# A graph network's attention step rebuilt around slots of one row range each

**Trace summary.** How to read it: one execution, slowest core, us unless ns; L and a number is a source line. 1 busy time by engine, 2 the same in 40 slices (tenths; PEclk the granted TensorE clock), 3 DMA queues, 4 the chain that set the end, 5 groups by cost and what they waited for, 6 DMA issues and landing times. The chain is left out here.

```text
span 10094.1 us, 230796 instructions
## 1 busy us (share of the span) xinstructions
PE 7613.1 (75%) x57684; PEld 6217.2 (62%) x57685; DVE 6541.7 (65%) x21964; ACT 4780.6 (47%) x15313; POOL 6825.2 (68%) x7080
## 2 busy tenths in 40 slices
PE   5889888888688988888588899888836444444443
PEld 2677777776377777777457777777733333333332
DVE  4788888887688888888768888888873222222223
ACT  1666666666366666666446666666622000000000
POOL 1777777776177777777437777777723777777775
PEclk5999999999599999999869999999977555555555
DMA  2222222224122222222312222222235111111114
GB/s 77 54 54 54 54 54 54 54 54 45 37 54 54 54 54 54 54 54 54 31 51 54 54 54 54 54 54 54 54 32 216 27 27 27 27 27 27 27 27 31
DMA packets 585005, 511.12 MB, mean 51 GB/s; under 512 B 411554, under 2 KB 459149, under 8 KB 584798
## 3 DMA queue, kind: packets, MB, share of 16 engines
q0 software_dynamic: 226272, 406.06, 20.5%
q1 hardware_dynamic: 342890, 99.33, 4.1%
q10 hardware_dynamic: 15764, 4.80, 0.2%
HBM read 430.45 MB, written 79.16 MB: 50 GB/s over the span
## 5 line engine op out<-in xcount | busy, mean ns | idle before, releaser
L694 POOL DMA_INDIRECT xs<-table,rec_in x5280 | 5025.2, 952 | 2243.8 <-issue 1567.8
L1258 POOL DMA_INDIRECT rows<-rel_table,rec_r x1760 | 1770.4, 1006 | 699.1 <-issue 531.1
L1343 PE MATMUL bank<-rows,hot_r 128*128 128x64 f32 x3520 | 1140.1, 444 | 1196.5 <-DMA rows<-rel_table,rec_r 624.7
L884 ACT ACTIVATE msg<-xs,msg 128x64 f32<-128x64 f32 x7920 | 2019.0, 338 | 0.0
L1029 DVE SCALAR_TENSOR_TENSOR acc<-acc,corr,bank 128x65 f32 x5280 | 1335.6, 277 | 827.6 <-issue 697.0
L987 DVE TENSOR_REDUCE tmax<-bank 128x2 f32<-128x512 f32 x2640 | 1804.7, 684 | 1.1 <-issue 1.1
L1343 PEld LDWEIGHTS bank<-rows,hot_r 128*128 128x128 f32 x3520 | 868.2, 313 | 1469.1 <-DVE acc L1389 646.8
L873 ACT ACTIVATE zl<-bank 128x512 f32<-128x512 f32 x1320 | 788.3, 597 | 1815.9 <-PE bank L764 1797.2
L795 PE MATMUL bank<-msg,hot_e 128*128 128x130 f32 x10560 | 1482.6, 283 | 10.9 <-DVE acc L1029 10.9
L806 PE MATMUL bank<-a,zl 128*128 128x128 f32 x10560 | 1392.7, 275 | 0.0
L1389 DVE TENSOR_TENSOR acc<-acc,bank 128x64 f32 x880 | 194.7, 221 | 1819.8 <-PE bank L1343 1819.8
(11 more groups left out here) (164 smaller groups left out, 8436.2 us busy)
## 6 DMA issues: line engine op xcount, KB each, us to landing
xs<-table,rec_in POOLq DMA_INDIRECT x5280
rel_table<-xls SPq DMA_DIRECT2D x98, 512.0 KB, 3.1
rows<-rel_table,rec_r POOLq DMA_INDIRECT x1760, 2.5
rec_in<-recs SPq DMA_DIRECT2D x1320, 8.0 KB
table<-zl SPq DMA_DIRECT2D x147, 128.0 KB, 1.8
rec_r<-recs SPq DMA_DIRECT2D x440, 8.0 KB, 1.8
recs<-blank SPq DMA_DIRECT2D x1, 3520.0 KB, 9.7
h<-in_x ACTq DMA_DIRECT2D x3, 800.0 KB
```

Source lines behind the costliest of these rows:

```text
L694: nc.gpsimd.indirect_dma_start(xs[:, j * GROUP + s, :], None, table, bass.IndirectOffsetOnAxis(ap=rec[:, j, s, 0:1], axis=0)).then_inc(gat ...
L884: last = nc.scalar.activation(msg[:, j % 2, s, hd, 0:D], xs[:, j * GROUP + s, hd * D:(hd + 1) * D], ACT.Copy, scale=msg[:, j % 2, s, hd, D ...
L1258: nc.gpsimd.indirect_dma_start(rows[:, slot, :], None, rel_table, bass.IndirectOffsetOnAxis(ap=rec[:, i, s, 2:3], axis=0)).then_inc(gather ...
L1343: nc.tensor.matmul(ps_s[i // 2 % 4], hot[:, i // 4, i % 4, :], rows[:, i % 8, :], start=(i % 2 == 0), stop=(i % 2 == 1)).then_inc(s_ready, 1)
```

**Starting point.**

| | before |
|---|---|
| measured, median of 3 (lowest to highest) | 10112.48 us (10111.42 to 10114.7) |
| the profiled execution's own time | 10095.86 us |
| its span in the trace | 10094.1 us |
| busy: PE (TensorE) | 7613.1 us, 75% |
| busy: DVE (VectorE) | 6541.7 us, 65% |
| busy: ACT (ScalarE) | 4780.6 us, 47% |
| busy: POOL (GpSimd) | 6825.2 us, 68% |
| data moved | 511.12 MB, 51 GB/s |

**Reference program.**

```python
def _gat_layer(x, src, dst, W, b, a, Wr):
    xl = (x @ W + b).reshape(-1, H, F)                  # H = 2 heads, F = 64
    s = jax.nn.leaky_relu(xl[dst] + xl[src], SLOPE)
    logits = jnp.einsum('ehf,hf->eh', s, a)
    m = jax.ops.segment_max(logits, dst, num_segments=N)
    ex = jnp.exp(logits - m[dst])
    denom = jax.ops.segment_sum(ex, dst, num_segments=N)
    alpha = ex / denom[dst]
    out = jax.ops.segment_sum(xl[src] * alpha[:, :, None], dst, num_segments=N)
    out = out + (x @ Wr)[:, None, :]
    out = jax.nn.elu(out)
    return out.mean(axis=1)
...
x = _layernorm(x + three_gat_layers(x))
# relations: m[e] = x[src[e]] @ weight[edge_type[e]]
x = _layernorm(x + segment_sum(m, dst))
```

**Patch.** A slot no longer belongs to a unit of two: each has one window of its own, and there are 1,664 slots, 416 steps of four. The maximum is no longer kept by window. Logits of 16 slots (a batch, two heads) are laid out as 32 rows of 128 edges, and since the edges are sorted, scans along the rows and along the chain of 16 slots, with masks made once in the setup, give every edge the maximum of its own target as far as it is known in the batch. The accumulator of a window is rescaled once in a batch instead of once a unit. The target rows come by four loads of 64 KB a step from the table in device memory, in float32, in place of the three bfloat16 parts in SBUF. The messages of a step are formed by VectorE alone, eight steps after its rows were turned, and the rings of loaded rows hold 16 steps. In the relation stage each slot has its own sum, and its ring also holds 16 groups of four.

```diff
 GROUP = 4
-SLOTS = 1760
-UNIT = 2
...
+SLOTS = 1664
+SLOT_COLS = SLOTS // P
+STEPS = SLOTS // GROUP
+BATCH = 16
+BATCHES = SLOTS // BATCH
+MASK = 3 * P + 2
...
+            nc.vector.tensor_tensor(mask[:, :, 1:P], node[:, :, 1:P], node[:, :, 0:P - 1], ALU.is_equal).then_inc(masked, 1)
+            nc.vector.tensor_tensor(mask[:, :, P + 1:2 * P + 1], node[:, :, :], node[:, :, 0:1].to_broadcast(wide), ALU.is_equal).then_inc(masked, 1)
+            nc.vector.tensor_tensor(mask[:, :, 2 * P + 1:3 * P + 1], node[:, :, :], node[:, :, P - 1:P].to_broadcast(wide), ALU.is_equal).then_inc(masked, 1)
...
-    LOGITS, NORM, CHANGE, MESSAGE, SUM, ADD = 1, 2, 2, 3, 4, 5
+    LOGITS, ROWS_AT, CHAIN_AT, REST_AT, MESSAGE, ADD = 1, 5, 6, 7, 8, 9
...
+                def load_windows(n, i, fresh):
+                    q = i % 4
+                    ws = windows(mybir.EngineType.SP, n * (RING * GROUP) + i * GROUP, GROUP)
                     if not fresh:
+                        sp.wait_ge(z_ready, l * STEPS + n * RING + (i - 3))
+                        sp.sem_inc(k["begun"], 1)
+                    for s in range(GROUP):
+                        sp.dma_start(xlw[:, q * GROUP + s, :], table[bass.ds(ws[s] * P, P), :]).then_inc(xlw_loaded[q], 16)
...
+                def gather(n, i, fresh):
                     if not fresh:
...
+                def step(n, i, l):
+                    g = l * STEPS + n * RING + i
+                    if stage(n, i, 0):
                         pe.wait_ge(hotT_ready, g + 1)
+                        pe.wait_ge(xlw_loaded[i % 4], l * (STEPS * 16) + n * (RING * 16) + (i // 4 * 64 + 64))
+                        pe.wait_ge(gathered[i], l * (BODIES * 64) + n * 64 + 64)
+                        if later(n, i, 2):
+                            pe.wait_ge(zl_ready, g - 1)
                         z = ps_z[i % 2]
                         for s in range(GROUP):
                             nc.tensor.matmul(z[:, s * P:s * P + P], xs[:, i * GROUP + s, :], k["ident"][:, :], start=(s == 0), stop=False,
                                              is_transpose=True, **ONE)
+                        for s in range(GROUP):
+                            last = nc.tensor.matmul(z[:, s * P:s * P + P], xlw[:, i % 4 * GROUP + s, :], hotT[:, i % 2, s * P:s * P + P],
+                                                    start=False, stop=True, **ONE)
                         last.then_inc(z_ready, 1)
+                    if stage(n, i, LOGITS):
+                        j = (i - LOGITS) % RING
+                        at = j // PER % 2
                         pe.wait_ge(zl_ready, g)
+                        if j % PER == 0 and later(n, i, LOGITS + 2 * PER):
+                            pe.wait_ge(below_done, l * BATCHES + batch_of(n, i - LOGITS) - 1)
                         for s in range(GROUP):
+                            slot = j % PER * GROUP + s
+                            last = nc.tensor.matmul(ps_l[at], slide[:, BATCH - 1 - slot:3 * BATCH - 1 - slot], zl[:, j % 2, s * P:s * P + P],
+                                                    start=(slot == 0), stop=(slot == BATCH - 1), **ONE)
+                        last.then_inc(logits_ready, 1)
+                    if stage(n, i, -1):
+                        turn_hot(n, i + 1, l)
+                    if i % PER == ROWS_AT % PER and stage(n, i, ROWS_AT):
...
+                        nc.tensor.transpose(ps_rows[at][:, 0:rows], ahead[:, P - 1:P], k["ident"][0:rows, 0:rows])
+                        nc.tensor.transpose(ps_rows[at][:, rows:2 * rows], local[:, 0:1], k["ident"][0:rows, 0:rows]).then_inc(rows_ready, 1)
+                    if i % PER == CHAIN_AT % PER and stage(n, i, CHAIN_AT):
...
+                        for side in range(2):
+                            nc.tensor.transpose(ps_cols[(i - CHAIN_AT) // PER % 2][:, side:side + 1], sides[:, side, :, :].rearrange("p h s -> p (h s)"), k["ident"][0:1, 0:1])
+                        pe.wait_ge(fall_done, b + 1)
...
+                        nc.tensor.matmul(ps_fall, hot[0:1, first, :], fall[:, :], start=True, stop=True, **ONE).then_inc(cols_ready, 1)
+                    if i % PER == REST_AT % PER and stage(n, i, REST_AT):
...
+                        nc.tensor.transpose(ps_w, below[:, :], k["ident"][0:rows, 0:rows]).then_inc(w_ready, 1)
+                    if stage(n, i, MESSAGE):
+                        j = (i - MESSAGE) % RING
+                        pe.wait_ge(msg_ready, g - (MESSAGE - 1))
+                        for s in range(GROUP):
+                            if s % 2 == 0 and later(n, i, MESSAGE + 1):
+                                pe.wait_ge(acc_done, (g - MESSAGE - 1) * GROUP + (s + 2))
+                            last = nc.tensor.matmul(ps_s[s // 2][:, s % 2, :, :], hot[:, j * GROUP + s, :], msg[:, j % 2, s, :, :],
+                                                    start=True, stop=True, **ONE)
                         last.then_inc(s_ready, 1)
...
+                def step(n, i, l):
+                    g = l * STEPS + n * RING + i
+                    if stage(n, i, 0):
                         act.wait_ge(z_ready, g + 1)
+                        if later(n, i, 2):
+                            act.wait_ge(logits_ready, g - 1)
+                        nc.scalar.activation(zl[:, i % 2, :], ps_z[i % 2], ACT.Copy, scale=0.2).then_inc(z02_ready, 1)
+                    if stage(n, i, -1):
+                        turned_hot(n, i + 1, l)
+                    if i % PER == REST_AT % PER and stage(n, i, REST_AT):
+                        b = l * BATCHES + batch_of(n, i - REST_AT)
+                        act.wait_ge(cols_ready, b + 1)
+                        if later(n, i, REST_AT + PER):
+                            act.wait_ge(shrunk, b)
+                        nc.scalar.activation(shrink[:, :], ps_fall, ACT.Exp).then_inc(shrink_ready, 1)
+                    if stage(n, i, MESSAGE):
+                        j = (i - MESSAGE) % RING
+                        part = j % PER
+                        b = l * BATCHES + batch_of(n, i - MESSAGE)
+                        if part == 0:
+                            act.wait_ge(w_ready, b + 1)
+                            if later(n, i, MESSAGE + 2 * PER):
+                                act.wait_ge(p_ready, g - MESSAGE - PER)
+                            nc.scalar.activation(weight[:, j // PER % 2, :], ps_w, ACT.Exp).then_inc(exp_done, 1)
+                        act.wait_ge(exp_done, b + 1)
+                        if later(n, i, MESSAGE + 2):
+                            act.wait_ge(s_ready, g - MESSAGE - 1)
+                        nc.scalar.activation(msg[:, j % 2, :, :, D],
+                                             weight[:, j // PER % 2, :].rearrange("p (h s) -> p s h", h=HEADS)[:, part * GROUP:part * GROUP + GROUP, :],
+                                             ACT.Copy).then_inc(p_ready, 1)
...
+                    def shrink_acc():
...
+                        a = acc[:, bass.ds(ws[0] * (HEADS * (D + 1)), HEADS * (D + 1))].rearrange("p (h f) -> p h f", h=HEADS)
+                        nc.vector.tensor_tensor(a, a, shrink[:, :].unsqueeze(2).to_broadcast([P, HEADS, D + 1]), ALU.mult).then_inc(shrunk, 1)
+                    def add(s):
+                        if s == 0:
+                            dve.wait_ge(s_ready, g - (ADD - 1))
+                            if (i - ADD) % PER == 0:
+                                dve.wait_ge(shrunk, l * BATCHES + batch_of(n, i - ADD) + 1)
+                            else:
+                                dve.wait_ge(acc_done, done)
+                        else:
+                            dve.wait_ge(acc_done, done + s)
+                        a = acc[:, bass.ds(ws[s] * (HEADS * (D + 1)), HEADS * (D + 1))]
+                        nc.vector.tensor_tensor(a, a, ps_s[s // 2][:, s % 2, :, :].rearrange("p h f -> p (h f)"), ALU.add).then_inc(acc_done, 1)
                     def leaky_relu():
...
+                        nc.vector.tensor_tensor(zl[:, i % 2, :], ps_z[i % 2], zl[:, i % 2, :], ALU.max).then_inc(zl_ready, 1)
...
                     def message():
+                        j = (i - MESSAGE) % RING
                         dve.wait_ge(p_ready, g - (MESSAGE - 1))
+                        nc.vector.tensor_tensor(msg[:, j % 2, :, :, 0:D], xs[:, j * GROUP:j * GROUP + GROUP, :].rearrange("p s (h f) -> p s h f", h=HEADS),
+                                                msg[:, j % 2, :, :, D:D + 1].to_broadcast([P, GROUP, HEADS, D]), ALU.mult).then_inc(msg_ready, 1)
...
+                        nc.vector.tensor_tensor_scan(ahead[:, :], mask[:, at, 0:P], ps_l[at], -BIG, ALU.add, ALU.max).then_inc(ahead_done, 1)
...
+                        nc.vector.tensor_tensor_scan(local[:, ::-1], mask[:, at, 1:P + 1][:, ::-1], ahead[:, ::-1], -BIG,
+                                                     ALU.add, ALU.max).then_inc(local_done, 1)
...
```

(172 more changed lines are left out.)

767 lines of the change are left out of this document (380 added, 387 removed).

**Estimate beforehand.** The prediction took a 6.0 us loop through TensorE, ScalarE and VectorE as the layers' bound, replacing GpSimd's 5.03 us: layers add about 880 us, relations give back 127, setup adds 35, about 790 more; 10,900 us expected, between 10,400 and 11,450.

**After the run.** New time over old: 1.0525, so slower.

| | before | after |
|---|---|---|
| measured, median (lowest to highest) | 10112.53 us (10111.42 to 10114.7) | 10642.86 us (10634.9 to 10655.23) |
| after by before, 95% interval | | 1.0525 [1.0507, 1.0543] |
| span of the profiled execution | 10094.1 us | 10653.4 us |
| first layer, first to last ScalarE copy of z | 2218.8 us | 2456.5 us |
| relation stage, first to last indirect load | 2324.2 us | 2122.8 us |

The kernel became 5.25% slower. In the two traces the three layers grew by 712 us (6656.1 to 7367.7). The stretches between them and behind the last one grew by 54 us, the relation stage gave back 201, and the setup 7. That makes the 559 us by which the spans differ.

The account below looks back on a forecast made before the run.

Parts of the forecast that it names:

- The direction and the bound: Whole kernel: slower (chance 0.86), as a loop through the messages, longer than GpSimd's 5.03 us a step, becomes the bound.
- VectorE's batch work and the loads of target rows: Layer steps: VectorE's batch work and the extra window loads should fit beside the loop.
- The size of the step: Layers: a step estimated at 6.0 us, 416 steps a layer, against 440 steps of 5.03 us before.
- The sum of the loop: Layer step: durations from transposes to message products sum to 5.86 us, with none of the next step's TensorE work inside.
- two exponentials a batch: Layers: two more exponentials per four steps stand before the weights' copy, about 0.2 us each, making the step 6.0 us.
- The layers: Three layers: 283 us more each from longer steps, some 10 us for drain; about 880 us added in all.
- The relation stage: Relation stretch: still bound by GpSimd at 1.318 us a slot; 96 fewer slots give back 127 us.
- The setup: Setup before the layers: making the masks adds some 35 us.
- the longer drain: End of each layer: some 10 us more for a longer drain.
- The rival that the prediction named: Whole kernel: engines overlap better, GpSimd stays the bound, about 9,660 us; chance of faster 0.12.

**Why the prediction was right, and which of its terms were off.**

**The cause.** The change made the kernel slower because TensorE, at the end of each step, multiplies messages that VectorE makes in that same step, behind the step's leaky relu and behind weights that ScalarE copies only after it has copied the turned one-hot. So TensorE, ScalarE, VectorE and TensorE follow one another, and the next step can't begin before the round is closed. With those products moved one step later, and the sums with them, the kernel took 9764.95 us, 0.969 of the kernel before, where the change took 1.0525. With the products one step later but two of the sums still behind the leaky relu it was 9813.13 us (0.9735), and with only the sums moved ahead of it, the products where they were, 10727.5 us (1.064).

**The direction and the bound were right.** The prediction said that GpSimd's loads, which set the pace before (5.03 us a step), would cease to be the bound, and that a loop through the messages would take their place. The trace after shows it: GpSimd's wait for VectorE grew from 7.6 to 166.0 us in 1,000, and TensorE's wait for messages is 206.0 us. The prediction also put VectorE's batch work and the loads of target rows beside the loop, at no cost. That held: with the products one step later, the same work and loads fit in a step of 5.17 us, which GpSimd sets.

**The size of the step came out right by luck: two errors nearly cancel.** It was put at 6.0 us, and it is 5.92 us in the first layer.
- The sum of the loop, 5.86 us, was too long. The clean step is 5.41 us. Its terms were durations, and work that follows on the same engine begins before the duration in the trace has ended. From start to start the round is, with the prediction's term in brackets: z with its transposes 1.42 us (1.75), logits 0.99 (1.12), the turned one-hot 0.44 (0.39), its copy 0.49 (0.60), the weights' copy 0.24 (0.19), the messages 0.83 (0.69) and their products 1.00 (1.12). The 0.14 us a step that was added for two exponentials a batch came to some 0.08: with the gap told of below filled, the step with the one takes 5.6 to 5.7 us and the step with the other 5.47, against 5.40.
- TensorE's clock was left out. Once in a batch of four steps, where the exponential of the weights stands ahead of the messages, TensorE's gap is 1.8 to 1.9 us, and in most batches the clock falls behind it: in one of them the granted clock was 0.59 instead of 1.00 for some 3.5 us. Filling that gap with products that nothing reads took the mean step from 5.92 to 5.59 us and the kernel from 1.0525 to 1.0212 of the one before. The same products put into a gap of 0.7 us gave nothing (1.063). So the lower clock costs about 0.33 us of a mean step, nearly as much as the loop itself (5.41 us against 5.05 before, by 2218.8 us over 439 steps). The Trainium skill, in "TensorE: Matmul & The Clock Gate", section "What's actually happening", says that a gate passes the array's clock at one of two rates and sets it by how busy the engine has been of late. The trace agrees, with 0.93 granted in a layer of the change and 0.99 once the gap is filled.
- The rest of a mean step, about 0.18 us, is in the steps with the exponentials and in a pause of VectorE of about 4 us once in a pass of 16 steps. With that gap filled, the step with the pause takes about 6.8 us instead of 5.4, which is 0.09 of a mean step. No run took that pause away; with the products one step later it is still there (2.6 to 3.1 us) and costs nothing that shows. A packet of code begins within 0.5 us of the start of each of the first layer's 23 pauses, and the queue for code has 497 packets against 44. That suggests that the code of the long loop body is loaded anew on each pass; this is argued and not shown, since no run shortened the body. The Trainium skill, in "Runtime: NRT & Kernel Launch", section "Instruction fetch mechanics", says that a taken branch to code which the engine does not hold has to wait until it is loaded. The trace agrees as far as the pause and the packet come together between two passes.

**The smaller terms.** The layers were put at +849 us (3 x 283) and came to +712: a layer is some 40 us shorter than 416 steps of 6.0 us, and the layer before was 2,219 us and not 2,213. The relation stage was put at -127 us, for its 96 slots fewer, and gave 201: each slot also went from 1.321 to 1.276 us, as the mean load in it took 969 ns instead of 1006; why was not tried. The setup was put at +35 and came to -7. Between the layers and behind them it is +54 us, where some 30 were forecast for the longer drain. The sum, +790, was 231 us over the 559 between the two traces and 260 over the 530 between the medians (10642.86 us where 10,900 was expected).

**The rival that the prediction named** (the engines overlap, GpSimd remains the bound, 9,660 us) is nearly what the kernel does once the products come a step later: 9764.95 us. It failed by the order of the work and not for want of overlap in the engines.

**What to carry to other kernels.**

Follow a step's last product back to its start: if it needs another engine's result that itself hangs on this step's first product, the engines take turns, however much each is relieved, and a busy share that falls on all of them at once is a sign of it (here TensorE's went from 90 to 74% and GpSimd's from 76 to 64%, in 1,000 us of the first layer). Moving the consumer one stage later, with the same instructions and buffers, was worth 8% here. Wherever such turns leave TensorE a gap, look at the granted clock behind it as well: here the gap was paid for twice.

**What the runs showed of the hardware.**

- Four products that nobody reads, 1.1 us in all, put once in four steps into TensorE's long gap, made a kernel faster by 3%: the granted clock in its layers was 0.99 instead of 0.93.
- The gap alone does not bring the clock down: the kernel before had a gap of 1.84 us ahead of its transposes (at 1512.92 us), and the one with the products a step later has gaps of 1.7 and 2.0 us there, at granted clocks of 1.00 and 0.98 over 1,000 us. In the first layer the lower level came within 2 us behind 88 of 106 gaps over 1.5 us in the change, and behind 16 of 70 with the products a step later. What else it takes was not tried.
- An indirect load of 128 rows kept GpSimd for 951 ns on average with 54 GB/s moving, and for 989 ns with 105 GB/s; its median is 944 ns in both. Those 38 ns, four times a step, are enough for the step of 5.17 us instead of 5.05 in the run with the later products. Up to 91 GB/s traffic did not lengthen the loads (947 ns in the change itself); what does in that run was not tried.
- VectorE stood still for 3.7 to 4.6 us between two passes of a loop body of 16 steps (23 times in the first layer), and a packet of code began within 0.5 us of the start of each pause. With the products a step later the pauses were 2.6 to 3.1 us long and cost nothing that shows.
